# Random-feature attention: q's and k's rounding and squaring on ACT, spread over the exponentials of heads 11 to 15

## What was changed

The helper `pieces` (round, square, round the square) is cut in three. Before, it ran whole after the exponential of head 10 for q, and of head 13 for k. Now q's three operations come after the exponentials of heads 11, 12 and 13, k's rounding after that of head 14, and k's two others after that of head 15. The order among the six, and the count that each brings the semaphore `z_high` to, is the same.

```diff
-                def pieces(m, which):
-
-                    base = (m * 2 + which) * 3
+                def high_lin(m, which):
                     act.wait_ge(lin_out, m * LIN + (which + 1) * G)
                     nc.scalar.activation(zh[:, :, which, 0:S], lin[:, :, which, 0:S], ACT.Copy).then_inc(z_high, 1)
+
+                def square(m, which):
                     nc.scalar.activation(sq[:, :, which, 0:S], lin[:, :, which, 0:S], ACT.Square).then_inc(z_high, 1)
-                    act.wait_ge(z_high, base + 2)
+
+                def high_square(m, which):
+                    act.wait_ge(z_high, (m * 2 + which) * 3 + 2)
                     nc.scalar.activation(sqh[:, :, which, 0:S], sq[:, :, which, 0:S], ACT.Copy).then_inc(z_high, 1)
...
                         if not (isinstance(n, int) and n >= B - 2):
                             if h == 7:
                                 xt_out(n + 2)
-                            if h == 10:
-                                pieces(n + 2, 0)
+                            if h == 11:
+                                high_lin(n + 2, 0)
+                            if h == 12:
+                                square(n + 2, 0)
                             if h == 13:
-                                pieces(n + 2, 1)
+                                high_square(n + 2, 0)
+                            if h == 14:
+                                high_lin(n + 2, 1)
+                            if h == 15:
+                                square(n + 2, 1)
+                                high_square(n + 2, 1)
```

More of the change, by code:

```diff
@@ L1303, in start @@
                         xt_out(m)
-                        pieces(m, 0)
-                        pieces(m, 1)
+                        for which in range(2):
+                            high_lin(m, which)
+                            square(m, which)
+                            high_square(m, which)
                 def body(it, s, first, last):
```

## The computation

```python
def _phi(x, omega):
    m = omega.shape[1]
    proj = jnp.einsum('bhtd,dm->bhtm', x, omega)
    norm_sq_half = 0.5 * jnp.sum(x * x, axis=-1, keepdims=True)
    return jnp.exp(proj - norm_sq_half) / math.sqrt(m)
...
q = q * scale
k = k * scale
phi_q = _phi(q, omega)
phi_k = _phi(k, omega)
kv = phi_k[..., :, None] * v[..., None, :]
S = jnp.cumsum(kv, axis=2)
Z = jnp.cumsum(phi_k, axis=2)
num = jnp.einsum('bhtm,bhtmd->bhtd', phi_q, S)
den = jnp.einsum('bhtm,bhtm->bht', phi_q, Z)[..., None] + EPS
y = num / den
```

## Baseline

| what | value |
| --- | --- |
| time, median of 3 runs | 3693.87 us (3684.25 to 3694.54) |
| profiled execution: time, span | 3686.79 us, 3685.0 us |
| PE, ACT, DVE, POOL busy, 1660 to 2150 us (490 us) | 445.75, 178.63, 331.82, 96.17 us |
| granted PE clock in the same stretch | 0.99 of full speed |
| exponential of one head (ACT, L1313), x256 | 587 ns |
| zh, sq, sqh (ACT, L1296, L1297, L1299), x32 each | 621, 604, 621 ns |
| subtraction for sq (POOL, L68), x32 | 1248 ns |
| first matmuls of two heads in a row (PE, L1360) | 1857.61 and 1859.13 us |

### One profiled run, no edit

How to read it: one execution, slowest core, us unless ns; L and a number is a source line. 1 busy time by engine, 2 the same in 40 slices (tenths; PEclk the granted TensorE clock), 3 DMA queues, 4 the chain that set the end, 5 groups by cost and what they waited for, 6 DMA issues and landing times. The chain is left out here.

```text
span 3685.0 us, 58925 instructions
## 1 busy us (share of the span) xinstructions
PE 3384.3 (92%) x19952; PEld 2973.1 (81%) x19952; DVE 2225.2 (60%) x4656; ACT 1086.9 (29%) x2467; POOL 501.1 (14%) x295
## 2 busy tenths in 40 slices
PE   8789898989896999959899878999999999999999
PEld 8688888888885888848888866888888888888887
DVE  7455555555554544446666676666666666666665
ACT  2233333333333222223333322222222222222222
POOL 2222222222210000021212220010101010000000
PEclk9889999999998999979999988999999999999999
DMA  1222222222211000045565520000000000000000
GB/s 29 46 32 41 38 41 38 41 38 41 38 27 51 1 1 0 1 120 135 132 144 128 130 73 35 0 23 0 23 0 23 0 23 0 23 1 22 0 19 26
DMA packets 83261, 145.88 MB, mean 40 GB/s; under 512 B 8336, under 2 KB 62717, under 8 KB 81439
## 3 DMA queue, kind: packets, MB, share of 16 engines
q1 hardware_dynamic: 83134, 144.08, 17.8%
HBM read 102.21 MB, written 41.84 MB: 39 GB/s over the span
## 5 line engine op out<-in xcount | busy, mean ns | idle before, releaser
L1790 PE MATMUL gm_down<-gm_w,gm_hh 128*125 128x512 f32 x2048 | 721.9, 394 | 5.3 <-DVE gm_hl L68 5.3
L1752 ACT ACTIVATE gm_hid<-gm_up,gm_b 128x500 f32<-128x500 f32 x512 | 347.5, 679 | 990.1 <-PE gm_up L1781 937.0
L1791 PE MATMUL gm_down<-gm_w,gm_hl 128*125 128x256 f32 x2048 | 575.0, 281 | 0.0
L1790 PEld LDWEIGHTS gm_down<-gm_w,gm_hh 128*125 128x125 f32 x2048 | 379.4, 185 | 103.3 <-DVE gm_hl L68 9.8
L1781 PE MATMUL gm_up<-gm_xh,gm_w1h 128*128 x1024 | 403.1, 394 | 14.0 <-ACT gm_hid L1752 12.3
L1781 PE MATMUL gm_up<-gm_xl,gm_w1h 128*128 x1024 | 401.3, 392 | 0.0
L1781 PE MATMUL gm_up<-gm_xh,gm_w1l 128*128 x1024 | 399.3, 390 | 0.0
L683 PE MATMUL at_score<-at_relx,at_qrow 128*128 128x112 f32 (+5 forms) x2048 | 395.7, 318 | 0.0
L1791 PEld LDWEIGHTS gm_down<-gm_w,gm_hl 128*125 128x125 f32 x2048 | 380.5, 186 | 2.9
L68 DVE TENSOR_TENSOR gm_hl<-gm_hid,gm_hh 128x500 fp32r<-128x500 f32 x512 | 347.8, 679 | 17.5
L580 ACT ACTIVATE at_prob<-at_score,at_nmax 128x112 f32<-128x112 f32 (+5 forms) x512 | 198.0, 392 | 519.9 <-DVE at_nmax L520 510.3
(11 more groups left out here) (259 smaller groups left out, 6430.2 us busy)
## 6 DMA issues: line engine op xcount, KB each, us to landing
at_qrep<-q_rows SPq DMA_DIRECT2D x256, 128.0 KB, 4.5
fe_stk<-z_pieces SPq DMA_DIRECT2D x16, 2048.0 KB, 16.2
gm_raw<-in_gm_w SPq DMA_DIRECT2D x16, 1024.0 KB, 5.0
z_pieces<-fe_zh SPq DMA_DIRECT2D x32, 256.0 KB
z_pieces<-fe_lin SPq DMA_DIRECT2D x32, 256.0 KB
z_pieces<-fe_sqh SPq DMA_DIRECT2D x32, 256.0 KB
z_pieces<-fe_sq SPq DMA_DIRECT2D x32, 256.0 KB
fe_stk<-z_pieces SPq DMA_DIRECT2D x16, 512.0 KB, 6.8
```

What stands on the lines that cost most here:

```text
L1752: nc.scalar.activation(hid[f % 2][:, :], up[f % 4][:, 0:CHUNK], ACT.Relu, bias=b1[:, ds(e, 1), f:f + 1].rearrange("p a f -> p (a f)")).the ...
L1790: nc.tensor.matmul(down[t][0:ROWS, :], hh[:, f, rows], w2[:, f, :, :].rearrange("p a d -> p (a d)"), start=(f == 0), stop=False)
L1791: last = nc.tensor.matmul(down[t][0:ROWS, 0:D], hl[:, f, rows], w2h[:, f, :], start=False, stop=(f == FT - 1))
```

## Forecast, written ahead of the run

It took the DMA wait as the new limit: about 2.5 us saved in each of 12 or 13 periods, 3.5 in the first, about 1 over the last two, together some 36 us, giving 3658 us, range 3643 to 3673.

## Timing with the edit

Change in run time: -1.0%.

| | before | with the change |
| --- | --- | --- |
| time, median | 3694.20 us (4 runs, 3684.25 to 3694.63) | 3650.51 us (4 runs, 3644.24 to 3657.73) |
| ratio | | 0.9899, 95% interval 0.9871 to 0.9927 |
| profiled execution: time, span | 3686.79, 3685.0 us | 3657.73, 3655.9 us |
| stage: first to last feature matmul | 545.6 us | 509.7 us |

The kernel is 43.7 us faster. The stage itself is 35.9 us shorter in the trace. The other stages hold the same instructions, and the whole of one kernel scatters by 10 us and more between runs, so the stage's own length is used beside it from here on. Each stage length is that of one profiled execution, and how far it scatters was not measured. PE's busy time in the whole kernel is the same (3384.3 and 3384.4 us): what went is waiting.

What follows compares the result with a forecast made beforehand.

Steps and rivals of the forecast that it cites:

- the two waits of a sequence: At the two groups of pieces, PE waits for ACT's late exponential: about 3.4 us of each 34.6 us period.
- PE's own period: In this stage, PE's own work on one sequence was taken as 31.2 us.
- bound of 32.3 us a period: Path through DRAM after the change: two sequences need at least 64.5 us, or 32.3 us each.
- the 2.5 us: Saving per period with the DMA wait as new limit: about 2.5 us in each of 12 or 13 periods.
- Spread, the pieces fit: On ACT, one piece behind an exponential makes 1.21 us, under a head's 1.52 us, so nearly all of PE's wait goes.
- The way through DRAM takes part of it back: Stores start some 2.6 us after head 0, then 30.7 us to the use of stk: this DMA wait limits.
- The first period and the last two: At the stage's ends, savings of 3.5 us in the first period and about 1 us over the last two.
- The way to the other side: Later stores make the DMA wait replace ACT's whole, plus 2.6 us at the end: 3697 us; slower had chance 0.02.

## Review

### Why the prediction was right

The forecast was 3658 us, within 3643 to 3673, and the median came out at 3650.5 us against 3694.2 us before, ratio 0.9899 (0.9871 to 0.9927). In the trace, the stage from its first to its last feature matmul went from 545.6 to 509.7 us, by 35.9 us; the forecast was 36 us. The other 8 us of the medians' difference have no cause in the stage. They are likely scatter: they lie within the interval of the ratio, which is 21 us wide, and the two profiled executions differ by 29.1 us only.

**Main cause: ACT no longer holds up the exponential that PE needs next.** ACT works its instructions in the order given. Before, q's and k's pieces stood right behind the exponentials of heads 10 and 13, when DVE had not made their input. Timeline of the kernel before around q's pieces:

```profile
1857.61 0.48 PE L1360 MATMUL fe_phi_ps<-fe_stk,fe_wst 80*128 80x500 f32 x1
...
1859.70 0.60 ACT L1297 ACTIVATE fe_sq<-fe_lin 128x500 f32<-128x500 f32 x1
1860.33 0.62 ACT L1299 ACTIVATE fe_sqh<-fe_sq 128x500 fp32r<-128x500 f32 x1
...
1860.86 1.05 ACT L1313 ACTIVATE fe_phi<-fe_phi_ps 128x500 f32<-128x500 f32 x2
...
1861.48 0.29 PEld L1366 LDWEIGHTS fe_att_ps<-fe_phi 128*125 128x125 f32 x2 [2.18 <-ACT fe_phi L1313]
```

ACT had stood 1.98 us for q's linear part before it could start these pieces at 1859.17. The features of head 11 were done at 1858.09 (1857.61 and 0.48 us), their exponential started at 1860.86, and PE, by its weight load, stood 2.18 us. At k's pieces it stood again:

```profile
1870.56 0.69 PE L1366 MATMUL fe_att_ps<-fe_phi 128*125 128x250 f32 x2 [1.30 <-ACT fe_phi L1313]
```

Two such places a sequence made 3.7 us of a period of 34.6 us: with every wait gone, in the changed kernel with half of the stores left out, the period is 30.9 us. The change took 28 of the 29 waits of these matmuls away. With the three operations kept together and only moved from heads 10 and 13 to heads 11 and 14, the kernel took 3647.6 us against 3692.6 us (ratio 0.9884, 0.9848 to 0.9919) and the stage 501.9 us, so what counts is where the pieces stand, not that they are spread one a head. The Trainium skill, page "TensorE: Matmul & The Clock Gate", section "Architectural detail: the array is 16× 32×32, not 1× 128×128", says that ACT's and DVE's queues are strictly first in, first out. The trace agrees: the exponential whose input had been ready for 2.77 us ran behind three operations, the first of which had no input yet.

**The sizes of the waits.** The prediction took 3.4 us for the two waits of a sequence, and 31.2 us for PE's own period; it was 3.7 and 30.9 us. Its step from there to the saving is loose: its bound of 32.3 us a period leaves 2.3 us of 34.6, not the 2.5 us that it then counted "in each of 12 or 13 periods" (15 periods, less the first and the last two, are 12). With 2.3 us its sum is 32 us. The trace has 2.53 us in each of the 12 (34.98 to 32.45 us on average, stretches of lower clock included), since PE's own period is shorter than it took. So two of its sizes were a little off and the 2.5 us came out in part by luck.

**"Spread, the pieces fit": right.** An exponential of 0.59 and a piece of 0.62 us lie within a head of 1.52 us, and not one wait of `attend` on ACT was left beside the one at the stage's start. It was needlessly strict: in the run just told, 1.85 us of q's pieces behind one exponential cost PE nothing, since its products for k lay between, and k's cost about 0.1 us.

**"The way through DRAM takes part of it back": right, and shown.** The prediction said that stores starting 2.6 us after head 0, with 30.7 us from first store to use, bound two sequences at 64.5 us, 32.3 us each. Measured: stores 2.6 us after head 0's undelayed start, 30.5 us from store to use (2018.64 to 2049.18), and 31.9 us a period over the last eight before the final one, in turn about 31.3 and 32.6. The bound with the measured terms is (30.9 + 2.6 + 30.5) / 2 = 32.0 us. PE's waits on `stk` after the first rose from 2.9 to 17.3 us. With only half of the stores made, and read back twice to keep PE's work the same, those waits fell to 0.3 us, the stage to 484.6 us and the kernel to 3622.6 us against 3687.1 us before (that kernel leaves out the term -|x|^2/2). So the waits on `stk` cost the change up to 25 us of this stage, of which up to 7 us are the clock that falls behind the longest of them. Late stores alone don't make these waits: with only k's operations moved the stores were as late and the period at least 33.0 us, and one wait was left after the first (5.2 us, for the last sequence). With the three operations kept together the stores started about 1 us earlier, and the waits summed to 11.0 us. The clock behind the longest wait of the changed kernel:

```profile
1692.00:1695.00 3.00, 0.82 (x2) 0.74 (x3) 0.36 (x1) 0.00 (x0) 1.17 (x1) 0.74 0.12 15
1695.00:1698.00 3.00, 3.00 (x10) 2.58 (x10) 1.51 (x4) 0.65 (x2) 0.00 (x0) 0.50 0.48 156
```

(Stretch, us, busy time of PE, PEld, DVE, ACT, POOL, granted clock, DMA share, GB/s; PE had waited 3.37 us for `stk` up to 1694.18.) The prediction left the clock out. Its sum held all the same, as the clock's dips (a few us each in which the granted clock falls towards half, behind a wait) took about 7 us of the stage in both kernels: before, mostly behind waits on ACT, and after, behind waits on `stk`. That these two are equal was luck: with only q's operations moved no dip was left, and with only k's moved they took 22 us.

**The first period and the last two.** 3.5 us and 1 us were forecast; the trace has 4.6 us (34.4 to 29.8 us; the clock is at half at the start of both, a little longer before) and 1.0 us (65.4 to 64.4 us).

**The way to the other side** (a wait on DMA that replaces ACT's whole, 3697 us) named a wait that did come, but not in that size: by the bound above it needed a way through DRAM of 35.7 us ((30.9 + 2.6 + 35.7) / 2 = 34.6, the old period), 5 us longer than it is.

**What is open.** Moving q's pieces alone gave nearly the whole gain (3654.8 us, ratio 0.9908, stage 509.1 us), and moving k's alone a small part of it (3679.6 us, ratio 0.9975, stage 539.1 us). Their periods without a dip, 32.45 and 33.0 us, put q's place at 2.1 us and k's at 1.6 us a sequence, so over 14 sequences the stage should lose some 30 and 22 us. It lost 36.5 and 6.5 us, and the clock makes most of the difference: after 1640 us the first run has no dip, the second has eleven behind waits on ACT. Why the clock falls behind some of the equal waits of 1.87 us and not behind others was not found.

### What to carry to other kernels

On an engine that works in order, put a side operation behind the point where its input is surely ready, and where the engine that waits for the next result has other work; a small move can be worth as much as spreading it. Then follow where the side work's own result goes: started later, it can become the next limit, and the bound is one period of PE's own work, plus the lateness, plus the whole of the way, spread over the periods that lie between (two here). Where a period is cut, read the granted clock too: here a wait of 1.87 us at times cost about 1.5 us more in lower clock behind it.

### What the runs showed of the hardware

The granted clock of PE fell to half (from 2.4 to 1.2 GHz) behind some single waits of PE within an otherwise busy stretch. Behind waits of 1.87 us it fell for about 3 us, at a cost of about 1.5 us: after 3 of the 14 such waits of the kernel before, and after 11 of 14 with only k's operations moved. Behind the wait of 3.37 us of the changed kernel it stayed at half for about 6 us, which cost 2.9 us. In the kernel before:

```profile
1860.00:1863.00 3.00, 1.52 (x9) 1.43 (x10) 1.76 (x2) 1.87 (x4) 2.45 (x2) 0.97 0.96 197
1863.00:1866.00 3.00, 3.00 (x15) 2.91 (x15) 0.41 (x1) 0.00 (x0) 1.11 (x2) 0.50 0.01 0
```

With q's wait of 1.87 us gone and k's of 1.30 us kept, no fall was left in 1640 to 2138 us.

A matmul over fewer rows was slower in its surroundings. With 48 rows (500 columns) between matmuls over 125 and 128 rows, a head took 1.90 us, with 80 rows 1.52 us. Timeline with 48 rows:

```profile
1865.54 0.50 PE L1371 MATMUL fe_phi_ps<-fe_stk,fe_wst 48*128 48x500 f32 x1
1865.96 0.29 PEld L1377 LDWEIGHTS fe_att_ps<-fe_phi 128*125 128x125 f32 x2 [0.24 <-issue]
...
1867.44 0.50 PE L1371 MATMUL fe_phi_ps<-fe_stk,fe_wst 48*128 48x500 f32 x1
```

The next weight load starts 0.42 us after the 48-row matmul; with 80 rows, in the changed kernel, it starts 0.08 us after (1865.07 after 1864.99). The Trainium skill, page "TensorE: Matmul & The Clock Gate", section "Step-by-step: what each phase is for", says that weight loads are pulled ahead of matmuls in flight when the row groups don't conflict or the load goes to the background buffer, and that the time of a load goes by its columns, not its rows. The trace agrees on the time of the load itself: 0.18 us over 48 rows, 0.19 us over 80. But the load behind the matmul over 48 rows isn't pulled ahead, and this costs 0.38 us a head. Which rule sets it was not tried.
